# A state-space block with a feed-forward tail: one-function Softplus, a moved clamp, a new partition layout and new engine orders

**Trace summary.** How to read it: one execution, slowest core, us unless ns; L and a number is a source line. 1 busy time by engine, 2 the same in 40 slices (tenths; PEclk the granted TensorE clock), 3 DMA queues, 4 the chain that set the end, 5 groups by cost and what they waited for, 6 DMA issues and landing times.

```text
span 521.9 us, 6053 instructions
## 1 busy us (share of the span) xinstructions
PE 482.3 (92%) x1736; PEld 180.4 (35%) x1736; DVE 477.3 (91%) x231; ACT 467.9 (90%) x703; POOL 417.7 (80%) x191
## 2 busy tenths in 40 slices
PE   7867688999999999999999999999999998997985
PEld 5622323232333323233333333233333333231333
DVE  5599999999999999999999999999999999999811
ACT  6789799999999999999999999999999999787574
POOL 2368688796979989897979989897979888787842
PEclk9999899999999999999999999999999999897999
DMA  4386917446280836547390927447371818232000
GB/s 138 84 215 155 215 28 166 117 112 181 56 235 19 201 96 147 155 112 193 68 233 22 223 60 181 121 112 181 81 203 33 217 33 211 72 102 69 22 20 30
DMA packets 30527, 64.19 MB, mean 123 GB/s; under 512 B 6296, under 2 KB 8096, under 8 KB 30496
## 3 DMA queue, kind: packets, MB, share of 16 engines
q1 hardware_dynamic: 30304, 63.56, 48.4%
q10 hardware_dynamic: 192, 0.26, 0.2%
HBM read 9.27 MB, written 4.19 MB: 26 GB/s over the span
## 4 chain that ended last, share of the span: by engine, by line
DVE 63%; issue 25%; PE 6%; POOL 2%; SPq 2%; DMA 1%; ACT 1%; DVEq 1%; POOLq 0%; ACTq 0%
DVE state L703 38%; DVE driven L692 21%; DVE t L683 2%; SPq L196 1%; DVE x L672 1%; PE side L874 1%; PE side L893 1%; PE y_ps L846 1%; PE side L864 1%; DMA consts<-cols 1%; DVEq L58 1%; PE side L831 1%; POOL ob L338 0%; POOL ob L332 0%; DVE var_t L677 0%
## 5 line engine op out<-in xcount | busy, mean ns | idle before, releaser
L319 POOL TENSOR_TENSOR state<-state,C_rep 128x2048 f32<-128x2048 f32 (+1 forms) x68 | 291.6, 4288 | 64.9 <-DVE state L703 64.7
L703 DVE TENSOR_TENSOR_SCAN state<-decay,driven 128x2048 f32<-128x2048 f32 (+1 forms) x68 | 283.3, 4167 | 2.3 <-ACT decay L404 0.3
L404 ACT ACTIVATE decay<-rep,neg_a 128x510 f32<-128x510 f32 (+1 forms) x272 | 165.9, 685 | 0.0
L692 DVE SCALAR_TENSOR_TENSOR driven<-side,consts,rep 128x2048 f32<-128x2048 f32 (+1 forms) x68 | 151.7, 2231 | 11.6 <-DMA rep<-drive_in 5.5
L831 PE MATMUL side<-u,consts 128*128 128x512 f32 (+1 forms) x136 | 71.5, 608 | 6.2 <-ACT rstd_f L424 6.2
L846 PE MATMUL y_ps<-state,gather 128*32 128x512 f32 (+1 forms) x544 | 69.2, 582 | 2.7 <-POOL state L319 2.6
L864 PE MATMUL side<-x2r,w1c 128*128 128x512 f32 (+1 forms) x136 | 61.8, 591 | 6.5 <-DVE driven L692 4.1
L471 ACT ACTIVATE hid<-side,bias 128x512 f32<-128x512 f32 (+1 forms) x68 | 44.9, 662 | 16.9 <-PE side L864 15.3
L893 PE MATMUL side<-hid,w2c 128*128 128x512 f32 (+1 forms) x136 | 57.7, 567 | 0.0
L813 PE MATMUL side<-xr,conv_d 128*128 128x512 f32 (+1 forms) x102 | 45.2, 578 | 1.7 <-POOL xr L300 1.5
L831 PEld LDWEIGHTS side<-u,consts 128*128 128x128 f32 x136 | 23.8, 194 | 51.6 <-issue 27.8
(11 more groups left out here) (122 smaller groups left out, 597.0 us busy)
## 6 DMA issues: line engine op xcount, KB each, us to landing
rep<-drive_in SPq DMA_DIRECT2D x240, 128.0 KB, 2.4
C_rep<-c_sb SPq DMA_DIRECT2D x60, 256.0 KB, 4.7
xf<-xT SPq DMA_DIRECT2D x15, 256.0 KB, 3.5
xb<-xT SPq DMA_DIRECT2D x15, 256.0 KB, 3.9
outT<-ob SPq DMA_DIRECT2D x15, 256.0 KB, 2.7
rep<-drive_in SPq DMA_DIRECT2D x28, 64.0 KB, 2.0
C_rep<-c_sb SPq DMA_DIRECT2D x8, 128.0 KB, 2.8
consts<-cols SPq DMA_DIRECT2D x1, 512.0 KB, 3.7
```

What stands on the lines that cost most here:

```text
L319: g.tensor_tensor(h, h, wide(C_rep[:, c % 2, i], c).unsqueeze(1).broadcast_to([P, JS, width(c)]), ALU.mult).then_inc(s_gate, 1)
L404: last = a.activation(starts(groups(decay[:, n % DECAYS], c)[:, j]), starts(wide(rep[:, c % 2, j], c)), ACT.Exp, scale=neg_a[:, JS * i + j ...
L692: v.scalar_tensor_tensor(groups(driven, c), wide(side[SPREAD_BANK[i]], c).unsqueeze(1).broadcast_to([P, JS, width(c)]), col("bB")[:, i:i + ...
L703: v.tensor_tensor_scan(state[:, n % STATES, 0:size], decay[:, n % DECAYS, 0:size], driven[:, 0:size], 0.0, ALU.mult, ALU.add).then_inc(s_s ...
```

**Starting point.**

- time, median of 3 runs: 524.31 us (523.02 to 525.6)
- the profiled execution: 523.73 us, span 521.9 us
- TensorE busy: 482.3 us (92%)
- VectorE busy: 477.3 us (91%)
- ScalarE busy: 467.9 us (90%)
- GpSimd busy: 417.7 us (80%)
- DMA queue q1: 63.56 MB, 48.4% of 16 engines

**Computes.**

```python
x = L0_attn_x
x = x + attn(_layernorm(x), ...)
x = x + ffn(_layernorm(x), ...)

# attn, per sequence; A is 128 channels x 16 states
u = silu(conv3(x))                              # along time, per channel
Bcoeff, Ccoeff = split(u @ W_bc + b_bc)         # 16 states each
dt = softplus((u @ W_dt + b_dt) @ W_dtp + b_dtp)
h[t] = exp(A * dt[t]) * h[t-1] + Bcoeff[t] * x[t] * dt[t]    # per channel and state
y[t] = sum over the states of Ccoeff[t] * h[t]
return y + x * Dcoeff

# ffn
h = layer_norm(x, ln1_g, ln1_b)
h = gelu(h @ ternary_quant(w1).T + b1)          # 512 hidden
h = layer_norm(h, ln2_g, ln2_b)
return h @ ternary_quant(w2).T + b2
```

**Patch.**

- Softplus is one function of ScalarE with a table of its own, in place of Relu, Abs, Exp and Ln on ScalarE and a sum on GpSimd. It is made for chunk s + 2 right after its Silu.
- The variance of the tail comes from one product with `rep_var`; the square of the mean is written into the upper half of `sums`. Before, two products accumulated.
- The clamp of that variance is a Relu on ScalarE, with epsilon added as the bias of the Ln. Before, it was one operation of VectorE.
- The partitions of a unit are (channel, state) and no longer (state, channel), so that one DMA with a broadcast source replicates a group, in place of four.
- C is made on 16 partitions, written to device memory, and read back from there broadcast over the channels.
- The order of work on every engine is new, and so is the choice of PSUM banks.

```diff
-FIRST_BANK = (0, 1, 2, 0)
-SPREAD_BANK = (2, 2, 1, 1)
+FIRST_BANK = (0, 2, 1, 0)
+SPREAD_BANK = (2, 1, 1, 2)
...
         def replicate_group(eng, c, j):
-            for n in range(PER):
-                eng.dma_start(rep[LANES * n:LANES * (n + 1), c % 2, j, 0:2 * width(c)],
-                              drive_in[LANES * j:LANES * (j + 1), c % 2, 0:2 * width(c)]).then_inc(s_rep[c % 2][j], 16)
+            rows = drive_in[LANES * j:LANES * (j + 1), c % 2, 0:2 * width(c)]
+            eng.dma_start(rep[:, c % 2, j, 0:2 * width(c)],
+                          rows.unsqueeze(1).broadcast_to([LANES, PER, 2 * width(c)])).then_inc(s_rep[c % 2][j], 16)
...
+            def put_C(c):
+                sp.wait_ge(s_c, c + 1)
+                for i in range(UNITS):
+                    wait(sp, s_C[c % 2][i], 16 * (c // 2))
+                sp.dma_start(c_rows[c % 2, :, 0:width(c)], wide(c_sb[:, c % 2], c)).then_inc(s_put[c % 2], 16)
+
             def spread_C(c):
-                sp.wait_ge(s_c, c + 1)
+                sp.wait_ge(s_put[c % 2], half(c))
                 wait(sp, s_gate, UNITS * (c - 1))
                 for i in range(UNITS):
-                    rows = wide(c_sb[LANES * i:LANES * (i + 1), c % 2], c)
+                    rows = c_rows[c % 2, PER * i:PER * (i + 1), 0:width(c)]
                     sp.dma_start(wide(C_rep[:, c % 2, i], c),
-                                 rows.unsqueeze(1).broadcast_to([LANES, PER, width(c)])).then_inc(s_C[c % 2][i], 16)
+                                 rows.unsqueeze(0).broadcast_to([LANES, PER, width(c)])).then_inc(s_C[c % 2][i], 16)
...
# SyncE's loop
             for s in range(1, n_chunks - 1):
-                if live(s - 4):
-                    store(s - 4)
-                if live(s + 4):
-                    load_front(s + 4)
-                load_back(s - 1)
-                spread_C(s)
+                load_back(s)
                 replicate(s + 1)
+                put_C(s + 1)
+                spread_C(s + 1)
+                if live(s - 3):
+                    store(s - 3)
+                if live(s + 5):
+                    load_front(s + 5)
...
# GpSimd
-            def time_step(c):
-                pool.wait_ge(s_ln, c + 1)
-                for j in range(JS):
-                    wait(pool, s_rep[c % 2][j], PER * 16 * (c // 2))
-                g.tensor_tensor(wide(drive_in[:, c % 2], c), wide(relu_pre, c), wide(soft_pre, c), ALU.add).then_inc(s_dt, 1)
...
             for s in range(1, n_chunks - 1):
                 time_z(s + 1)
                 gate(s, 0)
+                if live(s + 3):
+                    front_scale(s + 3)
+                if live(s - 3):
+                    result(s - 3)
                 back_scale(s - 1)
                 gate(s, 1)
                 gate(s, 2)
+                if live(s - 2):
+                    result_base(s - 2)
                 gate(s, 3)
-                if live(s + 3):
-                    front_scale(s + 3)
-                if live(s + 2):
-                    time_step(s + 2)
-                result_base(s - 1)
-                if live(s - 2):
-                    result(s - 2)
...
# ScalarE
-                a.activation(wide(relu_pre, c), wide(side[0], c), ACT.Relu, bias=b_pre[:, 0:1])
-                a.activation(wide(soft_pre, c), wide(side[0], c), ACT.Abs, bias=b_pre[:, 0:1]).then_inc(s_abs, 1)
-                act.wait_ge(s_abs, c + 1)
-                a.activation(wide(soft_pre, c), wide(soft_pre, c), ACT.Exp, scale=-1.0).then_inc(s_exp, 1)
-                act.wait_ge(s_exp, c + 1)
-                a.activation(wide(soft_pre, c), wide(soft_pre, c), ACT.Ln, bias=1.0).then_inc(s_ln, 1)
+                for j in range(JS):
+                    wait(act, s_rep[c % 2][j], 16 * (c // 2))
+                a.activation(wide(drive_in[:, c % 2], c), wide(side[1], c), ACT.Softplus,
+                             bias=b_pre[:, 0:1]).then_inc(s_dt, 1)
...
+                h = slice(P // 2, P)
+                a.activation(wide(sums[h], c), wide(side[0][h], c), ACT.Square).then_inc(s_m2, 1)
+
+            def clamp(c):
+                act.wait_ge(s_e2, c + 1)
+                wait(act, s_t1, c)
+                a.activation(wide(rstd_t, c), wide(side[0], c), ACT.Relu).then_inc(s_clamp, 1)
...
# ScalarE's loop
             for s in range(1, n_chunks - 1):
-                if live(s - 2):
-                    copy_sums(s - 2)
-                if s == 15:
-                    act.preload_act_table_set(EXP_LN)
-                decays(s, 0)
-                if live(s - 2):
-                    mean_square(s - 2)
-                softplus(s + 1)
-                decays(s, 1)
-                copy_C(s + 1)
-                if live(s - 2):
-                    tail_rstd(s - 2)
-                if live(s + 3):
-                    front_square(s + 3)
-                    front_copy(s + 3)
-                back_square(s - 1)
-                decays(s, 2)
-                back_rstd(s - 1)
                 decays(s, 3)
                 act.preload_act_table_set(GELU)
                 gelu(s - 1)
                 squares(s - 1)
                 if live(s + 2):
                     act.preload_act_table_set(SILU)
                     silu(s + 2)
-                if live(s + 3):
-                    act.preload_act_table_set(EXP_LN)
-                    front_rstd(s + 3)
+                    act.preload_act_table_set(SOFTPLUS)
+                    softplus(s + 2)
+                act.preload_act_table_set(EXP_LN)
+                decays(s + 1, 0)
+                if live(s + 4):
+                    front_square(s + 4)
+                copy_sums(s - 1)
+                if live(s + 4):
+                    front_copy(s + 4)
+                if live(s + 2):
+                    copy_C(s + 2)
+                if live(s + 4):
+                    front_rstd(s + 4)
+                mean_square(s - 1)
+                decays(s + 1, 1)
+                clamp(s - 1)
+                back_square(s)
+                tail_rstd(s - 1)
+                decays(s + 1, 2)
+                back_rstd(s)
...
# VectorE's loop
-                if live(s - 2):
-                    clamp(s - 2)
-                residual(s - 1)
+                scan(s - 1, 0)
+                if live(s - 2):
+                    residual(s - 2)
...
# TensorE
             def hidden_sums(c, bank_read):
-                take(bank_read)
-                pe.wait_ge(s_gelu, HC * c + HC)
-                for n in range(2):
-                    if n == 1:
-                        pe.wait_ge(s_hsq, c + 1)
-                    for k in range(HC):
-                        last = mm(wide(side[1][LANES * k:LANES * (k + 1)], c), pick_sum[:, n],
-                                  (hid, hid_sq)[n][:, k, 0:width(c)],
-                                  start=(n == 0), stop=(n == 1), skip_group_check=True)
+                take(bank_read)
+                pe.wait_ge(s_hsq, c + 1)
+                for k in range(HC):
+                    for n, h in enumerate((hid_sq, hid)):
+                        at = LANES * (2 * n + k % 2)
+                        last = mm(wide(side[1][at:at + LANES], c), pick_sum[:, :], h[:, k, 0:width(c)],
+                                  start=(k < 2), stop=(k >= 2), skip_group_check=True)
...
             def tail_var(c, bank_read):
                 pe.wait_ge(s_m2, c + 1)
                 take(bank_read)
-                mm(wide(side[1], c), rep_sq[:, :], wide(sums, c), start=True, stop=False)
-                mm(wide(side[1], c), neg_ident[:, :], wide(mean_sq, c), start=False, stop=True).then_inc(s_e2, 1)
+                mm(wide(side[0], c), rep_var[:, :], wide(sums, c), start=True, stop=True).then_inc(s_e2, 1)
```

More of the change, by code:

```diff
@@ L411, in front_square @@
                 wait(act, s_var, c)
-                a.activation(wide(sq_f, c), wide(side[1], c), ACT.Square).then_inc(s_sq, 1)
+                a.activation(wide(sq_f, c), wide(side[0], c), ACT.Square).then_inc(s_sq, 1)
             def front_copy(c):
@@ L416, in front_copy @@
                 wait(act, s_xr, c)
-                a.copy(wide(xc, c), wide(side[1], c)).then_inc(s_xc, 1)
+                a.copy(wide(xc, c), wide(side[0], c)).then_inc(s_xc, 1)
             def front_rstd(c):
@@ L423, in front_rstd @@
                 wait(act, s_xr, c)
-                a.activation(wide(rstd_f, c), wide(side[2], c), ACT.Ln, bias=eps_f[:, 0:1]).then_inc(s_lnf, 1)
+                a.activation(wide(rstd_f, c), wide(side[1], c), ACT.Ln, bias=eps_f[:, 0:1]).then_inc(s_lnf, 1)
                 act.wait_ge(s_lnf, c + 1)
@@ L436, in softplus @@
                 act.wait_ge(s_pre, c + 1)
-                wait(act, s_dt, c)
-                a.activation(wide(relu_pre, c), wide(side[0], c), ACT.Relu, bias=b_pre[:, 0:1])
-                a.activation(wide(soft_pre, c), wide(side[0], c), ACT.Abs, bias=b_pre[:, 0:1]).then_inc(s_abs, 1)
-                act.wait_ge(s_abs, c + 1)
```

(114 more changed lines are left out.)

176 lines of the change are left out of this document (69 added, 107 removed).

**After the run.** Run time went up by 0.88%.

The changed kernel takes 529.70 us (median of four runs, 529.38 to 530.32) against 524.71 us before. The ratio is 1.0088, with a 95% interval of 1.0065 to 1.0110: slower by 0.9%, where a gain of 2% was forecast. The profiled span is 527.8 us, against 521.9 us before.

What follows compares the result with a forecast made beforehand. VectorE and TensorE were taken as nearly full, ScalarE with about one microsecond of room; VectorE's lowered floor led to a 28.7 us pass. Sum: 524.3 - 6.7 (loop) - 3.6 (start) - 1 (end) = 513 us, range 506 to 521.

Steps and rivals of the forecast that it cites:

- The start: Before the first drive: one issue per replicated group instead of four and a shorter time step bring it 3 to 4 us forward.
- VectorE's floor: In each repeated pass: without the 0.59 us clamp, VectorE's floor falls to about 28.55 us; the pass was put at 28.7.
- The removed and added work on ScalarE: In each pass: four operations of 2.50 us go; Softplus, its table load and the clamp add 2.5 us, leaving ScalarE as full.
- the two operations priced at 0.6 us: On ScalarE in each pass: Softplus and the clamp, about 0.6 us each, besides a table load of 1.28 us.
- The loop's sum: Over 15 full passes: each takes 28.7 us, 0.45 less than before, a gain of 6.7 us.
- The end: At the kernel's end: a gain counted as 1 us, with no further breakdown.
- The chance of 0.09 for slower: Whole kernel: probability given to a slower result, beside 0.80 for faster and 0.11 for same.
- the forecast strongest way there: In the pass: costlier Softplus or ScalarE waiting at its products makes it 29.7 us, time 529 us; slower had chance 0.09.

**Why the change made the kernel slower, and the prediction wrong.**

The changed kernel lost 6.75 us up to the first scan of chunk 2 and 3.86 us from the last chunk's first scan on; the repeated passes between gave back only 4.71 us. The main cause, and the one that runs show, is a single moved load. The change starts the 512 KB load of the weights as ScalarE's first instruction, ahead of the first chunk's input. With that load alone put back behind the first three chunk loads, the kernel took 525.83 us instead of 529.70, and was level with the kernel before (ratio 1.0007, 0.9982 to 1.0032; the change has 1.0088). All thirty runs with the load put back, twenty of them with other places mended too, took at most 528.89 us, and the four of the changed kernel at least 529.38 us. In the three profiled kernels that load early, the first centering starts at 4.58 to 4.70 us; in the three that load late, and in the kernel before, at 2.99 to 3.08 us. The 128 KB first input took 3.7 us from issue to landing beside the early load, which another queue carried, and 2.2 us with the load put back. The Trainium skill, page "DMA: Bandwidth & Descriptors", section "Issuing engines are not separate DMA queues", says that transfers interleave on the same 16 DMA engines whichever engine issued them; the trace agrees.

How the 1.6 us become some 4 us is only partly settled. In all three profiles with the early load TensorE's first products were slow, ten equal ones taking 2.50 us; with the load late they took 1.38 us in two profiles and 2.50 us in one, and that execution was the slowest of its ten. The first scan of chunk 2 comes at 75 to 77 us with fast products and at 79 to 80 us with slow ones. The granted clock reads 1.00 in the first 16 us of all of them, but the lengths of the products are those of the lower of TensorE's two levels (1.2 and 2.4 GHz): a centering of 256 tokens took 1.19 us at 4.58 us, and 1.19 us at 57.00 us where the clock reads 0.50, against 0.70 us where it reads 1.00. Every profile begins with slow products; the faster rate sets in at about 5 us in the kernel before and in the two fast profiles, and only around 10 us or later in the others. What decides this the rows don't show. Two profiles in which the input came on time were slow as well, so the late input isn't needed for it.

Point by point:

- **The start, forecast to gain 3.6 us: the step that failed most.** It lost 6.75 us. The argument looked at the replicated rows alone and took an earlier first drive as time saved. The drive did come 1.96 us sooner, and 5.27 us sooner with the weights load put back. But the first scan now follows the final constants, for which VectorE waits on TensorE: it came 2.08 us later in the changed kernel, and only 0.04 us sooner with the load put back. So the new order took the drive's whole gain. The argument also passed over the new place of the weights load, one moved line that even the shortened diff ahead of the prediction leaves out. The 2.6 us that stay at chunk 2 when the load is put back belong to the pass of chunk 1. A theory that a shared bank of PSUM, where TensorE's products land, costs them was not borne out: with the bank's order changed, the wait moved on by one unit (4.79 us of ScalarE, 2.94 us of VectorE), though at a lower clock. The pass is longer where TensorE's granted clock over it is lower: 27.8 us at 0.94 before, 30.4 us at 0.89 with the load put back, 31.8 us at 0.85 after the change. In the new order TensorE waits 3.12 us there for ScalarE's copy of C, and the clock then reads 0.50 for some 3 us. No run tested this alone, so the 2.6 us stay open.
- **VectorE's floor, about 28.55 us, would set the new pass, put at 28.7 us: wrong in what binds.** The pass is 28.96 us. The removed and added work on ScalarE came out as forecast, 2.50 against 2.49 us, partly by luck, as of the two operations priced at 0.6 us one took 0.69 and the other 0.49 us. But ScalarE, and not VectorE, is now the fullest engine, busy 29.32 of 30 us, and VectorE waits 0.30 us for its decays. Two runs show it. With the clamp left out of the loop the pass fell to 28.77 us; that only 0.19 of 0.49 us came back says that another limit stands close behind. With the clamp moved to ScalarE in the old kernel, and nothing else, the pass rose from 29.14 to 29.52 us and the time by 0.85%. The forecast 28.55 us was measured only where the front's work is done, in the passes of chunks 13 and 14.
- **The loop's sum, 6.7 us forecast:** 4.71 us came. The sign was right, but a pass gained about 0.18 us and not 0.45: the eleven passes from chunk 3 to chunk 14 saved 2.30 us, and nearly as much, 2.09 us, came from the two behind them.
- **The end, forecast to gain 1 us:** it lost 3.86 us. The loss stands within the last chunk, 18.46 us from its first to its last scan against 14.43 us before; from the last scan on, both kernels take nearly the same, 27.4 and 27.57 us. In that chunk the scaling of chunk 14 now stands one unit earlier, ahead of a drive, and waits 3.49 us for TensorE, where it waited 0.61 us; no run tested this order alone. Some 2.3 us go with TensorE's clock: the granted clock was 0.67 from 516 to 521 us, and two runs with a clock of 1.00 there, one with only chunk 1 reordered and one without the loop's clamps, took 43.5 and 43.6 us from the last chunk's first scan to the end instead of 45.86 us. The last eight products took 3.62 us instead of 1.89. About 1 us is the clamp's move: on ScalarE it stands between the variance and the table load for the Ln, which had run during the product before; with that load put ahead of the clamp, the stretch from the last scan took 24.67 us instead of 25.64 us, both at a clock of 1.00. These parts overlap and don't add up.
- **Softplus as one function, one product for the variance, C through device memory:** none shows as a cost in the repeated passes, and none was taken out alone. Softplus takes 0.69 us like other functions. The chance of 0.09 for slower was too small; the forecast strongest way there, a pass of 29.7 us, is not what happened.

Softplus starts 1.30 us after the start of its table load (275.56 to 276.86 us). The Trainium skill, page "ScalarE: Activation LUTs", section "What ACT_TABLE_LOAD costs", counts about 2.66 us for every switch, 1.28 us of load and a drain. In this kernel the measurement decides for 1.3 us. By the figure of that page of the Trainium skill the added switch would cost some 1.4 us more in every pass, as an estimate.

**What to carry to other kernels.**

When several engines are near full, price a move by the engine that receives the work: moved alone, a clamp that held VectorE 0.59 us made the pass 0.38 us longer on ScalarE. Read a diff for what it does ahead of the loop as carefully as for the loop: here one 512 KB load issued first on another queue delayed the small input that everything waits for, and putting it back was worth 3.9 us, where fourteen passes gave 4.7 us. Follow an early start to the next thing that depends on it: the first drive came up to 5.27 us sooner, and the scan behind it did not. Milestones of one engine that runs the same list in both kernels split a difference into start, loop and end before any theory is formed.

**What the runs showed that was not expected.**

The same ten products of TensorE took 1.38 us in some executions and 2.50 us in others within the first 11 us, at a recorded clock of 1.00, and the first scan of chunk 2 differed by some 4 us with it: 75.20 us in one run and 79.22 us in another that has the same code at the start. Ten runs of one kernel spread over 5.3 us (523.62 to 528.89), where four runs of the changed kernel lay within 1 us, so a profile of one execution can show a start that the median doesn't have.
